# Packed step words, rings of three, and a PSUM bank for VectorE in a graph attention kernel

**Profile.** How to read it: one execution, slowest core, us unless ns; L and a number is a source line. 1 busy time by engine, 2 the same in 40 slices (tenths; PEclk the granted TensorE clock), 3 DMA queues, 4 the chain that set the end, 5 groups by cost and what they waited for, 6 DMA issues and landing times. The chain is left out here.

```text
span 7316.1 us, 106681 instructions
## 1 busy us (share of the span) xinstructions
PE 5948.9 (81%) x21834; PEld 3012.9 (41%) x21834; DVE 4236.2 (58%) x13362; ACT 2800.2 (38%) x6729; POOL 3649.4 (50%) x3421
## 2 busy tenths in 40 slices
PE   5577888868888888888887468888888888879999
PEld 3222222223333333333333344555455555546666
DVE  4578999966666666666666853333333333344443
ACT  2003777724444444444444323333333333323332
POOL 0000000017777777777775457777777777710100
PEclk8657999989999999999999677766767667679999
DMA  2000000017777777777776034445544544510000
GB/s 85 34 0 0 0 0 0 0 41 213 212 209 212 213 212 213 208 213 209 211 212 163 21 97 133 133 133 133 134 133 133 134 133 133 125 21 15 15 15 10
DMA packets 309658, 825.53 MB, mean 113 GB/s; under 512 B 68514, under 2 KB 86024, under 8 KB 309288
## 3 DMA queue, kind: packets, MB, share of 16 engines
q0 software_dynamic: 216480, 677.55, 34.1%
q1 hardware_dynamic: 92808, 143.52, 6.6%
HBM read 794.49 MB, written 26.33 MB: 112 GB/s over the span
## 5 line engine op out<-in xcount | busy, mean ns | idle before, releaser
L1098 PE MATMUL heads_banks<-heads_rows,heads_hot 128*128 128x512 f32 x3328 | 1890.9, 677 | 318.3 <-DVE heads_rows L991 314.0
L945 POOL DMA_INDIRECT heads_rows<-table,shared_node_of x1664 | 1854.8, 1115 | 546.4 <-issue 481.4
L945 POOL DMA_INDIRECT out_rows<-table,shared_node_of x1664 | 1579.6, 949 | 533.2 <-issue 453.9
L1098 PE MATMUL out_banks<-out_rows,out_hot 128*128 128x256 f32 x3328 | 1565.5, 597 | 311.2 <-DVE out_hot L995 309.0
L1055 ACT ACTIVATE sums<-heads_banks x1664 | 993.9, 597 | 1326.9 <-PE heads_banks L1098 1326.8
L1055 ACT ACTIVATE late_sums<-out_banks x1664 | 639.0, 384 | 1415.3 <-PE out_banks L1098 1415.3
L991 DVE TENSOR_TENSOR heads_rows<-heads_rows,heads_weight 128x512 f32<-128x512 f32 x1664 | 1134.4, 682 | 0.0
L1098 PEld LDWEIGHTS out_banks<-out_rows,out_hot 128*128 128x128 f32 x3328 | 728.8, 271 | 526.4 <-issue 461.5
L1098 PEld LDWEIGHTS heads_banks<-heads_rows,heads_hot 128*128 128x128 f32 x3328 | 528.3, 200 | 596.4 <-issue 561.0
L485 POOL IOTA sort_member<- 1x1664 f32 x1 | 9.2, 9153 | 1313.3 <-PE sort_ps_b L872 1313.3
L842 PE MATMUL sort_ps_a<-sort_by_tile,sort_by_lane 125*128 125x365 f16 x1650 | 539.0, 329 | 148.6 <-ACT sort_by_lane L744 85.3
(11 more groups left out here) (318 smaller groups left out, 7047.9 us busy)
## 6 DMA issues: line engine op xcount, KB each, us to landing
heads_lanes<-lane_rows SPq DMA_DIRECT2D x208, 256.0 KB, 4.3
out_lanes<-lane_rows SPq DMA_DIRECT2D x208, 256.0 KB, 3.5
heads_rows<-table,shared_node_of POOLq DMA_INDIRECT x1664, 3.9
out_rows<-table,shared_node_of POOLq DMA_INDIRECT x1664
table<-proj_rows SPq DMA_DIRECT2D x48, 260.0 KB, 2.0
table<-mid_rows SPq DMA_DIRECT2D x48, 130.0 KB, 2.0
proj_x_raw<-in_x POOLq DMA_DIRECT2D x6, 896.0 KB, 5.7
moe_x_raw<-in_x POOLq DMA_DIRECT2D x7, 768.0 KB, 5.3
```

What stands on the lines that cost most here:

```text
L945: nc.gpsimd.indirect_dma_start(out=rows[:, g % RING, j, :], out_offset=None, in_=table[:, :], in_offset=bass.IndirectOffsetOnAxis(ap=node_ ...
L1098: nc.tensor.matmul(banks[:, bass.ds(info[j], width)], hot[:, g % HOTS, j, :], rows[:, g % RING, j, 0:width], start=False, stop=True, skip_ ...
```

**Timings so far.**

| what | value |
|---|---|
| time, median of 3 runs | 7316.89 us |
| time of the profiled execution | 7317.72 us |
| span of the profile | 7316.1 us |
| TensorE matmul busy | 5948.9 us (81%) |
| VectorE busy | 4236.2 us (58%) |
| ScalarE busy | 2800.2 us (38%) |
| GpSimd busy | 3649.4 us (50%) |

**Task.**

```python
def _gat_layer(x, src, dst, W, b, a, g, beta, N, concat):
    h = x @ W.T + b
    d = W.shape[0]
    s_src = h @ a[:d]
    s_dst = h @ a[d:]
    score = s_src[src] + s_dst[dst]
    e = jnp.exp(-jax.nn.leaky_relu(score, ALPHA))
    h_prime = jax.ops.segment_sum(e[:, None] * h[dst], src, num_segments=N)
    mu = jnp.mean(h_prime, axis=-1, keepdims=True)
    var = jnp.var(h_prime, axis=-1, keepdims=True)
    h_prime = (h_prime - mu) * jax.lax.rsqrt(var + LN_EPS) * g + beta
    return jax.nn.elu(h_prime) if concat else h_prime

heads = [_gat_layer(embeds, src, dst, W_heads[i], b_heads[i], ..., N, concat=True) for i in range(H)]
x = jnp.concatenate(heads, axis=1)
out = _gat_layer(x, src, dst, W_out, b_out, a_out, g_out, beta_out, N, concat=False)
```

**Patch.** Each group's fields are packed: eight bank numbers of two bits in one word for TensorE, four block numbers of six bits in another, and for ScalarE two words of two pairs each. A group's word is loaded and taken apart by divisions and remainders in registers; TensorE's bank word of the next group is loaded at the end of the group. The rings of the lanes, of the one-hot of layer two and of the transposed one-hot go from two to three, and the transposed one-hot is made five groups ahead and not four. In layer one a PSUM bank holds VectorE's copy of the iota row and of the weights of two groups, and VectorE reads those two there. The edits to the sort's row operations are cut to the packing itself.

```diff
 STEPS = -(-((EDGES + P * BLOCKS) // P) // P) * P
 GROUPS = STEPS // GROUP
 LANE_GROUPS = 2
-LANE_RING = 2
+LANE_RING = 3
 LANE_CHUNKS = GROUPS // LANE_GROUPS
 assert LANE_CHUNKS * LANE_GROUPS == GROUPS
 PIECES = 3
+BANK_BITS, BLOCK_BITS = 2, 6
 DST_LOW = 1024
 MAGIC = 1.5 * 2.0 ** 23
 SUM_BANKS = 3
...
+            def pack(into, row, bits, every):
+
+                so_far = word[:, 0:STEPS // every]
+                seq.mark(nc.vector.tensor_copy(so_far, field(row, every - 1, every)))
+                seq.wait()
+                for j in range(every - 2, -1, -1):
+                    seq.mark(nc.vector.scalar_tensor_tensor(into if j == 0 else so_far, so_far, float(1 << bits),
+                                                            field(row, j, every), ALU.mult, ALU.add))
+                    seq.wait()
+
+            pack(blocks_word, blocks, BLOCK_BITS, GROUP)
...
+            pack(banks_word, other, 2 * BANK_BITS, GROUP)
...
+            pack(sums_words, other, BANK_BITS + BLOCK_BITS, 2)
...
 AHEAD = 2
 SCORE_AHEAD = 3
-TURN_AHEAD = 4
+TURN_AHEAD = 5
 EACH_TURN = {"zeroed": 1, "split": 4, "is_split": 1, "hot_made": GROUPS, "turn_made": GROUPS, "scored": GROUPS, "reduced": GROUPS,
-             "added": GROUPS, "leaky": GROUPS, "is_weight": GROUPS, "ready": STEPS, "summed": STEPS, "taken": STEPS}
+             "added": GROUPS, "leaky": GROUPS, "is_weight": GROUPS, "brought": GROUPS, "ready": STEPS, "summed": STEPS, "taken": STEPS}
 def aggregate(nc, sems, k, name, s, layer, table, row, width, heads, s_src, node_of, local_of, step_info, lane_rows, sums_of,
...
         st = Stage(nc, ctx, sems, name)
         by_row = heads > 1
         RING = 6
-        HOTS = 3 if by_row else 2
-        TURNS = 2
+        HOTS = 3
+        TURNS = 3
         rows = st.sb("rows", [P, RING, GROUP, row])
         hot = st.sb("hot", [P, HOTS, GROUP, P])
         hot_t = st.sb("hot_t", [P, TURNS, GROUP * P], BF16)
...
         zeros = st.sb("zeros", [P, P], BF16)
         banks = st.ps("banks", [P, SUM_BANKS * 512])
         ps_s = st.ps("ps_s", [P, 2, 512])
+        ps_k = st.ps("ps_k", [P, 512]) if by_row else None
+        near = ps_k[:, 0:2 * GROUP * heads].rearrange("p (u j h) -> p u j h", u=2, h=heads) if by_row else None
+        iota = ps_k[:, 512 - P:512] if by_row else k["iota"]
         base = {n: layer * count for n, count in EACH_TURN.items()}
         loaded = st.sem("loaded") if loads else None
         gathered = [st.sem(f"gathered{u}") for u in range(RING)]
...
                 if g >= HOTS:
                     dve.wait_ge(s["summed"], base["summed"] + (g - HOTS + 1) * GROUP)
-                nc.vector.tensor_tensor(hot[:, g % HOTS, :, :], middle(k["iota"][:, :], GROUP),
+                nc.vector.tensor_tensor(hot[:, g % HOTS, :, :], middle(iota[:, :], GROUP),
                                         column(local_of[:, g * GROUP:(g + 1) * GROUP], P), ALU.is_equal)\
                     .then_inc(s["hot_made"], 1)
...
             def weigh(g, j):
                 if by_row:
                     by_head = rows[:, g % RING, j, 0:width].rearrange("p (h d) -> p h d", h=heads)
-                    nc.vector.tensor_tensor(by_head, by_head, column(weight[:, g % 3, j, :], width // heads), ALU.mult)\
+                    nc.vector.tensor_tensor(by_head, by_head, column(near[:, g % 2, j, :], width // heads), ALU.mult)\
                         .then_inc(s["ready"], 1)
                 else:
                     step = g * GROUP + j
...
                                             weight[:, g % 3, j, :], ALU.is_equal, ALU.mult).then_inc(s["ready"], 1)
             nc.vector.memset(zeros[:, :], 0.0).then_inc(s["zeroed"], 1)
+            if by_row:
+                nc.vector.tensor_copy(iota[:, :], k["iota"][:, :])
             seq.mark(nc.vector.tensor_copy(pieces[:, :, 0, :], s_src[:, :, :]))
             seq.wait()
             seq.mark(nc.vector.tensor_tensor(rest[:, 0, :, :], s_src[:, :, :], pieces[:, :, 0, :], ALU.subtract))
...
                 if not by_row and g >= HOTS:
                     dve.wait_ge(s["summed"], base["summed"] + (g - HOTS + 1) * GROUP)
+                if by_row:
+                    nc.vector.tensor_copy(near[:, g % 2, :, :], weight[:, g % 3, :, :]).then_inc(s["brought"], 1)
                 if g + AHEAD < GROUPS:
                     reduce_pieces(g + AHEAD)
+                if by_row:
+                    dve.wait_ge(s["brought"], base["brought"] + g + 1)
                 weigh(g, 0)
                 if g + AHEAD < GROUPS:
                     add_target(g + AHEAD)
...
                 nc.scalar.activation(weight[:, g % 3, :, :], score[:, g % 3, :, :], ACT.Exp, scale=-1.0)\
                     .then_inc(s["is_weight"], 1)
+            def sums_places(g):
+
+                _, words = nc.values_load_multi_w_load_instructions(
+                    step_info[32:33, 2 * g:2 * g + 2], engines=(mybir.EngineType.Activation,), min_val=0,
+                    max_val=(1 << 2 * (BANK_BITS + BLOCK_BITS)) - 1,
+                    skip_runtime_bounds_check_because="the sort writes them within bounds")
+                pairs = []
+                for j in range(GROUP):
+                    code = words[j // 2] // (1 << j % 2 * (BANK_BITS + BLOCK_BITS))
+                    pairs.append((nc.s_assert_within(code % (1 << BANK_BITS), 0, SUM_BANKS - 1,
+                                                     skip_runtime_bounds_check_because="a bank"),
+                                  nc.s_assert_within((code // (1 << BANK_BITS)) % (1 << BLOCK_BITS), 0, BLOCKS + NOWHERES - 1,
+                                                     skip_runtime_bounds_check_because="a block or none")))
+                return pairs
+
             for g in range(AHEAD):
                 make_weight(g)
             for g in range(GROUPS):
-                _, info = nc.values_load_multi_w_load_instructions(
-                    step_info[32:33, g * 2 * GROUP:(g + 1) * 2 * GROUP], engines=(mybir.EngineType.Activation,), min_val=0,
-                    max_val=SUM_BANKS * 512, skip_runtime_bounds_check_because="the sort writes them within bounds")
+                places = sums_places(g)
                 for j in range(GROUP):
                     step = g * GROUP + j
-                    bank = nc.s_assert_within(info[j], 0, (SUM_BANKS - 1) * 512, skip_runtime_bounds_check_because="a bank")
-                    place = nc.s_assert_within(info[GROUP + j], 0, BLOCKS + NOWHERES - 1, skip_runtime_bounds_check_because="a block or none")
+                    bank, place = places[j]
                     act.wait_ge(s["summed"], base["summed"] + step + 1)
-                    nc.scalar.activation(sums_of[:, bass.ds(place * width, width)], banks[:, bass.ds(bank, width)], ACT.Copy)\
+                    nc.scalar.activation(sums_of[:, bass.ds(place * width, width)], banks[:, bass.ds(bank * 512, width)], ACT.Copy)\
                         .then_inc(s["taken"], 1)
                     if j == 1 and g + AHEAD < GROUPS:
                         make_weight(g + AHEAD)
...
                     nc.tensor.matmul(banks[:, b * 512 + q * P:b * 512 + (q + 1) * P], zeros[:, :], zeros[:, :], start=True, stop=True)
             pe.wait_ge(s["is_split"], base["is_split"] + 1)
+            def one_word(at, bits):
+                _, words = nc.values_load_multi_w_load_instructions(
+                    step_info[0:1, at:at + 1], engines=(mybir.EngineType.PE,), min_val=0, max_val=(1 << bits) - 1,
+                    skip_runtime_bounds_check_because="the sort writes them within bounds")
+                return words[0]
+
             def source_scores(g):
-                _, blocks = nc.values_load_multi_w_load_instructions(
-                    step_info[64:65, g * GROUP:(g + 1) * GROUP], engines=(mybir.EngineType.PE,), min_val=0, max_val=BLOCKS - 1,
-                    skip_runtime_bounds_check_because="the sort writes them within bounds")
+                word = one_word(GROUPS + g, GROUP * BLOCK_BITS)
                 pe.wait_ge(s["turn_made"], base["turn_made"] + g + 1)
                 if g >= 2:
                     pe.wait_ge(s["reduced"], base["reduced"] + g - 1)
                 flat = pieces[:, :, :, :].rearrange("p b c h -> p (b c h)")
                 for j in range(GROUP):
+                    number = nc.s_assert_within((word // (1 << j * BLOCK_BITS)) % (1 << BLOCK_BITS), 0, BLOCKS - 1,
+                                                skip_runtime_bounds_check_because="a block")
                     ins = nc.tensor.matmul(ps_s[:, g % 2, j * EACH:(j + 1) * EACH], hot_t[:, g % TURNS, j * P:(j + 1) * P],
-                                           flat[:, bass.ds(blocks[j] * EACH, EACH)], start=True, stop=True)
+                                           flat[:, bass.ds(number * EACH, EACH)], start=True, stop=True)
                 ins.then_inc(s["scored"], 1)
+
+            def bank_at(word, bit):
```

(51 more changed lines are left out.)

**Predicted.** GpSimd's one-after-another indirect gathers were taken to set the pace in both layers. The terms -276 + 40 + 15 - 15 + 5 = -231 us gave 7086 us, between 7030 and 7225 us.

**After the run.** Faster: a run takes 2.7% less time than it did.

The changed kernel took 7118.26 us (median of 8 runs, 7114.8 to 7120.77) where the kernel before took 7316.27 us in the same comparison (8 runs, 7309.89 to 7319.08). The ratio is 0.9731, 95% interval 0.9721 to 0.9742: 198 us faster. The forecast was 7086 us, 7030 to 7225.

A forecast was written before the change was run, and what follows sets the result against it.

The forecast's parts named there:

- The main cause: Layer one: VectorE reading two SBUF operands holds up GpSimd's gathers, 1.44 against 0.94 us; a PSUM operand ends nearly all of it.
- that term: Layer one's gathers: at layer two's 949 ns, 1664 gathers save 1664 x 0.166 = 276 us.
- The 15 us held back for VectorE's small operations: Layer one: 15 us taken off the saving for small VectorE operations that still read SBUF twice.
- The loss of 40 us to hiccups of TensorE and of the transfers: Layer one: PE has only 0.16 us of slack a group, so hiccups of PE and transfers cost 40 us.
- The 15 us of gain from longer rings and packed words: Layer two: stays at GpSimd's pace; longer rings and fewer register loads give perhaps 15 us.
- The 5 us of packing in the sort: Sort: the extra packing costs about 5 us.
- The rival: Layer one: unpacking words costs TensorE's queue about 1.2 us a group, kernel about 7450 us; chance of slower 0.06.

**Why the prediction was right, and where it missed.**

**The main cause: right.** The prediction said that layer one went at the pace of GpSimd's gathers, that VectorE held these up while it read two operands from SBUF, and that one operand in PSUM would end that. The mean gather of layer one fell from 1115 to 946 ns, the 949 ns of layer two, which had been the estimate. With the whole change in place but VectorE's two copies in SBUF, the gather went to 1145 ns and the kernel to 1.0064 of the time before; with the PSUM bank alone and nothing else of the change, to 0.9598. So the operand's place gave all of the gain, and VectorE's multiplication became no faster by it (682 to 678 ns): it was only in the way. The kernel before shows it gather by gather: between 2000 and 3200 us the 151 gathers during which VectorE ran nothing took 0.95 us on the mean and 0.96 us at most, the 70 that met the row multiplication alone took 1.09 us on the mean and up to 1.39 us, and the 9 that met the making of the one-hot alone 1.14 us on the mean.

The Trainium skill's page "SBUF — State Buffer", in the section "SBUF: two separate sides", describes a pair of ports that VectorE and GpSimd share under an exclusive lock, which a VectorE operation with two SBUF inputs takes as well, against a GpSimd operation that reads SBUF. The traces agree: 1145 ns for a gather with both inputs in SBUF and 946 ns with one in PSUM, VectorE's row multiplication taking nearly the same (685 and 678 ns). That a lock is the means, no run here shows.

**The size of that term: nearly right.** Forecast 276 us, measured 280.7 us of GpSimd's busy time. The 15 us held back for VectorE's small operations that still read SBUF twice were not there: mean and median gather were 946 ns (in the kernel before, the 16 gathers that met only such an operation of 0.19 us, between 2000 and 3200 us, took 0.95 us at most), and the whole layer with the bank alone took 2080.9 us, against 1664 x (0.946 + 0.30) = 2073 us.

**The loss of 40 us to hiccups of TensorE and of the transfers: near its size by luck, the wrong reason.** Layer one did stay behind GpSimd's pace of 4.98 us, at 5.13 us a group, some 55 us more in all than with the bank alone. But that was no irregularity, and not the transfers: VectorE's waits for gathered rows had shrunk from 715 to 20 us. It was a regular 0.30 us a group in which TensorE waited for ScalarE's copy. The new division and remainder of ScalarE's words stand behind its wait for the sum, so a copy starts 0.35 us after the sum and not 0.14 us. With 0.60 us of copying and 0.32 us until TensorE goes on, this comes to 1.27 us, while the next sum, which is to hide it when only three banks go round, ends 0.97 us after the one before: 0.30 us are left. With unpacked words it was 0.15 + 0.60 + 0.23 = 0.98 us, and nearly nothing was left. Moving that arithmetic ahead of the wait, and nothing else, brought layer one to 2081.5 us and the kernel to 0.9599 of the time before; a fourth bank, with the arithmetic left where it was, did the same (2080.6 us, 0.9599).

**The 15 us of gain from longer rings and packed words: wrong, in its sign.** The rings gave nothing: with the bank and the rings and unpacked words the ratio was 0.9583 (0.9567 to 0.9599), without the rings 0.9598 (0.9578 to 0.9617). Layer two, where the gain was to be, went from 2085.3 to 2091.9 us, since its gathers already took 949 ns on the mean and waited for little but their own issue. Nor did the packing save loads: in both kernels TensorE runs two load instructions a group and ScalarE one; with packed words each only fills fewer registers. The words cost time: about 55 us in layer one, and some 10 us in the sort.

**The 5 us of packing in the sort: about half.** The first gather came 10.8 us later in the changed kernel. Between GpSimd's last instruction of the sort and its first gather, where the packing stands, it sat idle for 39.7 us in all three kernels with unpacked words and for 49.9 us in all five with packed ones: 10.2 us.

**The rival: the right kind of cost, mostly at the wrong engine.** The prediction feared 1.2 us a group for taking the words apart in TensorE's queue, a figure that no row stands behind. It became 0.30 us a group, some 0.2 us of it through ScalarE (0.35 and not 0.14 us from sum to copy) and some 0.1 us at TensorE (0.32 and not 0.23 us from copy to the next bank). TensorE's own divisions and remainders were all still there in the kernel with ScalarE's arithmetic moved, which ran at GpSimd's pace.

Together: -276 + 40 + 15 - 15 + 5 = -231 us, or 7086 us, forecast; measured 7118.26 us, which is -280.7 + 56.3 us in layer one, +10.8 ahead of it, and +5.5, +6.6 and +3.5 behind it: -198 us. The last three were not traced to a cause. The first term carried the forecast. That the 15 us held back for nothing made up for a part of the losses that were larger than forecast was luck.

**What to carry to other kernels.**

Where GpSimd issues indirect gathers and sets the pace, compare the duration of a gather while VectorE works with that while it is idle; if they differ, try one operand of VectorE's long two-operand operations in PSUM, even at the price of a small copy, although VectorE itself gains nothing. Index arithmetic in an instruction's addresses came out behind that instruction's wait here, though the source writes it ahead of the wait, and its time was then part of the handover (0.35 and not 0.14 us); look at the built program, force the arithmetic ahead of the wait, or give the ring one buffer more, above all on an engine that looks idle (ScalarE was busy for 39% of the span). And when a change has several parts, run the one that the profile asks for alone: here it was worth more than the whole.

**What was not expected of the hardware.**

TensorE's granted clock in layer two differed between kernels that run the same matmuls there at nearly the same pace. The stretch from 4700 to 5300 us of the changed kernel, and then of the one with ScalarE's arithmetic ahead of the wait (busy us of TensorE, its weight loads, VectorE, ScalarE, GpSimd; clock; share of the DMA engines; GB/s):

```profile
4700.00:5300.00 600.00, 581.27 (x1905) 332.04 (x1905) 205.50 (x958) 194.12 (x595) 454.68 (x478) 0.55 0.50 133
```

```profile
4700.00:5300.00 600.00, 518.36 (x1911) 295.97 (x1912) 209.84 (x955) 194.16 (x597) 454.37 (x479) 0.72 0.50 133
```

With 1905 and 1911 matmuls for the same work the granted clock was 0.55 in the one and 0.72 in the other (0.70 in the kernel before). Over this stretch it was 0.53 to 0.62 in the three kernels with ScalarE's arithmetic behind its wait and three banks for the sums, and 0.69 to 0.72 in the other five. A mean of 0.55 is close to the lower of the two levels, 1.2 of 2.4 GHz. TensorE looks 97% busy in the first, yet layer two took only 4 us longer, 2091.9 against 2087.7 us: it was GpSimd's pace, 454 us busy in both and its issue gaps between, that set it. A high busy share of TensorE at a low clock is no sign that TensorE is the limit. Why the clock fell was not tried.
